# A graph network kernel: the first tile's transpose in two parts, ahead of later loads, and the first aggregation ahead of two weight folds

## The chip, the cores and the metric

One Trainium2 chip, of which one core is used. The metric is device time in microseconds (us) of one execution. TensorE is written PE, VectorE DVE, ScalarE ACT, GpSimd POOL, SyncE SP.

## What is computed

128 graphs, each with 128 nodes of 128 features and an integer adjacency matrix. The input is normalized and cut at zero, goes through three rounds of a gated graph network with one set of GRU weights, and is added to x:

```python
def _gru_cell(inp, h, w_ih, w_hh, b_ih, b_hh):
    gi = inp @ w_ih.T + b_ih
    gh = h @ w_hh.T + b_hh
    i_r, i_z, i_n = jnp.split(gi, 3, axis=-1)
    h_r, h_z, h_n = jnp.split(gh, 3, axis=-1)
    r = jax.nn.sigmoid(i_r + h_r)
    z = jax.nn.sigmoid(i_z + h_z)
    n = jnp.tanh(i_n + r * h_n)
    return (1.0 - z) * n + z * h
A = (adj != 0).astype(x.dtype)
h = jnp.maximum(_layernorm(x, axis=-1), 0.0)
for i in range(3):
    m = jnp.einsum('bnd,de->bne', h, weight[i])
    aggr = jnp.einsum('bst,bsd->btd', A, m)
    h = _gru_cell(aggr, h, w_ih, w_hh, b_ih, b_hh)
return x + h
```

## The kernel before

Four graphs make a tile of 128 x 512, four tiles a batch, eight batches. A step is one layer of one tile, 12 steps a batch, 96 in all. The kernel is written engine by engine: each engine has its own program, the order in it is written out by hand, and semaphores join them. Steps are counted t = 0, 1, ...; slot t of each engine holds its part of step t and of its neighbours. The first steps (the head) are written out, then a loop runs over batches, then a tail.

Each float32 operand of a product is split in two float16 parts, a high part and a low part (the rest), and a product is three matmuls of 128 x 512 (lines 316, 317 and 318). `nat` holds the state with nodes on the partitions, `hT` the state with features on them; both have a high part (index 0) and a low part (index 1). DMA transposes on SP's queue turn one into the other. The weights of a layer and `w_ih` are multiplied into one another at the start: `fold(l)` on PE (line 392), copied and split by ACT and DVE into `wgi` (ACT L545 and L550, DVE L762).

A step on PE: `aggregate` (L332, eight matmuls with the adjacency, into `agg_ps`), ACT and DVE split that into `aggT` (L481, L653), PE multiplies `aggT` with `wgi` and `hT` with `whh` into `r_ps`, `z_ps` and `n_ps`; ACT takes the sigmoids and the tanh (L485, L490, L495), DVE does the reset (L703) and the new state (L691, L698), POOL multiplies z with the state (L869).

In the head, for tiles 0 to 3 of the first batch:
- Loads are issued by SP and ACT. SP's order is: halves of x tiles 0 and 1 (L287), the weights for the first fold (L288), adjacency 0, the weights of folds 1 and 2 (L290), adjacency 1, x tile 3 (L236), adjacency 2 and 3 (L244); then for each tile j a wait for its low part and its transpose into `hT` (L252), for j < 2 followed by the load of x tile j of the second batch.
- DVE takes the statistics of a tile (L738, L619), POOL the inverse standard deviation `rstd` (`inverse_std`, L824 and L826), DVE from both the `shift` (L625), ACT the normalized tile (L433) and the high part (L477, for tile 0 L465), DVE the low part (L757, for tile 0 L752).
- The adjacency is cast to float16 by `head_cast`: tiles 0, 1 and 3 on DVE (L640), tile 2 on POOL (L844). DVE's cast compares with `n_ps[:, 1, :]`, which holds zeros; so PE's first product into that buffer, `hidden_n` of step 1, waits for the cast of tile 3.
- POOL adds the two parts of `hT` to a float32 state (`first_h32`, L830).

The orders that matter on two engines are

```python
inverse_std(0, 2)
head_cast(2)
inverse_std(0, 3)
first_h32(0, 0)
```

on POOL, and on DVE

```python
reset(0, 0)
shifted(0, 3).then_inc(head_shift, 1)
head_cast(3)
agg_lo(0, 1)
head_first_lo(2)
new_state(HEAD, 0, 0)
```

PE begins with `keep_warm`: matmuls whose result nobody reads, twelve at the start, four after fold 0 and four after folds 1 and 2.

Of the kernel before, what the change touches and what calls it, by code (L numbers as in the profile page):

```python
# [6 lines left out]
QUAD = 4  # L7
TILE = QUAD * P
TILES = 4
# [75 lines left out]
def gnn_program(nc, x, x_t, adj, packed, out):  # L85
# [10 lines left out]
    with ExitStack() as ctx:  # L96
# [6 lines left out]
        def sem(name):  # L103
            return ctx.enter_context(nc.semaphore(name))
# [70 lines left out]
        warm_made, relu_made, head_zero, head_shift, head_normed, head_hi, head_lo = (  # L175
            sem("warm_made"), sem("relu_made"), sem("head_zero"), sem("head_shift"), sem("head_normed"),
            sem("head_hi"), sem("head_lo"))
        head_mean, head_hidden, fold_copied = sem("head_mean"), sem("head_hidden"), sem("fold_copied")


        w_made, halves_made = sem("w_made"), sem("halves_made")
# [39 lines left out]
        def loads_to(b):  # L221
            return b * 16 + 16
# [10 lines left out]
        @block.sync  # L233
        def _(sp):
            def load_x(b, j):
                sp.dma_start(x_nat[:, j, :], x_dram[b, j]).then_inc(x_loaded[j], 16)  # L236

            def load_xt(b, j):

                wait(sp, out_stored[j], b * 16)  # L240
                sp.dma_start(x_out[:, j, :], xt_dram[b, j]).then_inc(xt_loaded[j], 16)

            def load_adj(b, j):
                sp.dma_start(adj_raw[:, j, :], adj_dram[b, j]).then_inc(adj_loaded[j], 16)  # L244

            def turn_first(b, j):
                sp.wait_ge(first_lo_ready, made_to(b, j))
                sp.sem_inc(turns_begun, 1)
                turn_into_hT(j)

            def turn_into_hT(j):
                sp.dma_start_transpose(hT[:, 0, j].rearrange("p a (q n) -> p (a q) n", q=QUAD),  # L252
                                       nat[:, 0, j].rearrange("p a f -> p (a f)")).then_inc(first_T_ready[j], 16)

            def turn(b, t):
                l, j = layer_tile(t)
                sp.wait_ge(lo_ready, turns_to(b, t))
                sp.sem_inc(turns_begun, 1)
                sp.dma_start_transpose(nat[:, l + 1, j].rearrange("p a (q n) -> p (a q) n", q=QUAD),
                                       hT[:, l + 1, j].rearrange("p a f -> p (a f)")).then_inc(nat_ready[j], 16)  # L260

            def store(kind, b, t):
                j = layer_tile(t)[1]
                if final(kind, t) or next_to_final(kind, t):
                    sp.wait_ge(h_ready, steps_to(b, t))
                else:
                    sp.wait_ge(result_ready, lasts_to(b, t))
                cols = half(0) if final(kind, t) else slice(0, TILE)
                sp.dma_start(out_dram[b + t // STEPS, j][:, cols], x_out[:, j, cols]).then_inc(out_stored[j], 16)

            def slot(kind, b, t):
                if new := due(X_LOAD_AT, kind, b, t):
                    load_x(*new)
                if new := due(ADJ_LOAD_AT, kind, b, t):
                    sp.wait_ge(adj_ready[new[1]], new[0])
                    load_adj(*new)
                if live(kind, t - 1) and last_layer(t - 1):
                    store(kind, b, t - 1)
                if new := due(FIRST_LO_AT, kind, b, t):
                    turn_first(*new)  # L280
                if live(kind, t - 1) and not last_layer(t - 1):
                    turn(b, t - 1)
                if new := due(XT_LOAD_AT, kind, b, t, ahead=0):
                    load_xt(*new)

            for j in range(2):
                sp.dma_start(x_nat[:, j, 0:TILE // 2], x_dram[0, j][:, 0:TILE // 2]).then_inc(head_x[j][0], 16)  # L287
            sp.dma_start(w_raw[:, 0:WHH_AT], packed[:, 0:WHH_AT]).then_inc(wih_loaded, 16)  # L288
            load_adj(0, 0)
            sp.dma_start(w_raw[:, W_NEXT_AT:PACKED], packed[:, W_NEXT_AT:PACKED]).then_inc(next_loaded, 16)  # L290
            load_adj(0, 1)
            load_x(0, 3)
            load_adj(0, 2)
            load_adj(0, 3)
            for j in range(TILES):
                sp.wait_ge(head_lo, parts_to(j))
                turn_into_hT(j)
                if j < 2:
                    load_x(1, j)
            for t in range(FIRST):  # L300
                slot(HEAD, 0, t)
            with sp.Fori(0, batches - 3) as b:
                for t in range(FIRST, FIRST + STEPS):
                    slot(BODY, b, t)
            for t in range(LEAD, 2 * STEPS + 1):
                slot(TAIL, batches - 2, t)
            for j in range(TILES):

                sp.wait_ge(out_stored[j], 16 * (batches + (j + 1 == TILES)))

        @block.tensor
        def _(pe):
# [21 lines left out]
                                                adj16[:, j, q, :], start=(part == 0), stop=(part == 1))  # L334
                last.then_inc(agg_made, 1)

            def hidden_r(b, t):
                l, j = layer_tile(t)
                if l == 0:
                    pe.wait_ge(first_T_ready[j], loads_to(b + t // STEPS))  # L340
                else:
                    pe.wait_ge(lo_ready, turns_to(b, t - TILES))
                wait(pe, r_ready, steps_to(b, t - 1))
                product(r_ps[:, :], whh, hT[:, l, j], 0, last=False)
# [13 lines left out]
            def slot(kind, b, t, late=False, first=False):  # L358

                if live(kind, t):  # L360
                    l, j = layer_tile(t)
                    agg = aggT[:, t % 2]
                    pe.wait_ge(agg_lo_ready, steps_to(b, t))
                    product(r_ps[:, :], wgi[:, l], agg, 0, first=False).then_inc(r_made, 1)
                    if first:
                        product(n_ps[:, t % 2, :], whh, hT[:, l, j], 2).then_inc(head_hidden, 1)
                        pe.wait_ge(fold_copied, 1)
                    wait(pe, z_ready, steps_to(b, t - 1))
                    product(z_ps[:, :], whh, hT[:, l, j], 1, last=False)
                if live(kind, t + 1):  # L370
                    aggregate(kind, b, t + 1)
                if live(kind, t):
                    product(z_ps[:, :], wgi[:, l], agg, 1, first=False).then_inc(z_made, 1)
                if live(kind, t + 1) and not late:
                    hidden_r(b, t + 1)
                if final(kind, t):
                    for part in range(2):
                        pe.wait_ge(rgh_ready, steps_to(b, t) + part)
                        product(half_n(part), wgi[:, l], agg[:, :, half(part)], 2, first=False,
                                onto=True).then_inc(n_made, 1)  # L380
                elif live(kind, t):
                    pe.wait_ge(rgh_ready, steps_to(b, t))
                    product(n_ps[:, t % 2, :], wgi[:, l], agg, 2, first=False, onto=True).then_inc(n_made, 1)
                if live(kind, t + 1) and late:
                    hidden_r(b, t + 1)
                if live(kind, t + 1):
                    hidden_n(kind, b, t + 1)

# [6 lines left out]
            def keep_warm(n):  # L395

                for _ in range(n):
                    nc.tensor.matmul(r_ps[:, :], aggT[:, 1, 1, 0:P], aggT[:, 1, 1, :], start=True, stop=True)
# [3 lines left out]
            pe.wait_ge(wih_loaded, 16)  # L402
            fold(0)
            keep_warm(WARM_FOLDED)
            pe.wait_ge(next_loaded, 16)
            fold(1)
            fold(2)
            keep_warm(WARM_FOLDED)
            aggregate(HEAD, 0, 0)
            pe.wait_ge(wlo_ready, 1)  # L410
            hidden_r(0, 0)
            pe.wait_ge(wlo_ready, 2)
            slot(HEAD, 0, 0, late=True, first=True)
            for t in range(1, TILES - 1):
# [406 lines left out]
        def _(pool):  # L821
            def inverse_std(b, j):
                pool.wait_ge(moments_ready, tiles_to(b, j))
                nc.gpsimd.tensor_tensor(var_eps[:, j, :], mean_var[:, j, :, 1], eps[:, :], ALU.add).then_inc(eps_added, 1)  # L824
                pool.wait_ge(eps_added, tiles_to(b, j))
                nc.gpsimd.tensor_tensor(rstd[:, j, :], var_eps[:, j, :], minus_half[:, :], ALU.pow).then_inc(rstd_ready, 1)  # L826

            def first_h32(b, j):
                pool.wait_ge(first_T_ready[j], loads_to(b))
                nc.gpsimd.tensor_tensor(h32[:, 0, j, :], hT[:, 0, j, 0, :], hT[:, 0, j, 1, :],  # L830
                                        ALU.add).then_inc(first_h32_ready, 1)
# [67 lines left out]
            inverse_std(0, 2)  # L899
            head_cast(2)  # L900
            inverse_std(0, 3)
            first_h32(0, 0)
            times_state(HEAD, 0, 0)
            first_h32(0, 1)
# [42 lines left out]
```

## Time and the profile before

| | us |
|---|---|
| median of 3 runs | 439.59 |
| lowest, highest | 439.14, 441.25 |
| the profiled execution, its own time | 439.43 |
| its span | 437.6 |
| PE busy | 428.1 |
| DVE, ACT, POOL busy | 344.5, 344.1, 334.7 |

The span is what the profiler's records cover; the own time is that of the same execution as measured from outside. An engine is busy while it runs instructions, with semaphores and the issuing of DMAs left out. Times in the rows count from the span's start. The page gives the granted clock of PE as nine tenths or more in each of its 40 slices.

### The profile page before, as it was taken

The page shows a single profiled execution, that of the slowest core. Times are in us where ns is not written, and L with a number is a line of the kernel's source. Part 1 is how long each engine was busy: PE and PEld are TensorE (multiplying, and loading weights), DVE is VectorE, ACT ScalarE, POOL GpSimd, SP SyncE. Part 2 cuts the span into 40 slices and gives each one's busy share as a digit, 9 for nine tenths or more (in the row PEclk, how much of TensorE's full clock was granted, in tenths as well). Part 3 has the DMA queues.
Part 4 walks back from the last instruction along what each step waited for, and adds up shares of the span by engine and source line. Part 5 has one row for each costly group of instructions (what it writes and reads, how often), then busy time and mean ns, then how long its engine had stood idle before and what let it go on. Part 6 is the DMA issues. An engine that isn't in the chain of part 4 may idle for free.

```text
span 437.6 us, 8225 instructions
## 1 busy us (share of the span) xinstructions
PE 428.1 (98%) x2528; PEld 214.2 (49%) x2528; DVE 344.5 (79%) x738; ACT 344.1 (79%) x621; POOL 334.7 (76%) x309
## 2 busy tenths in 40 slices
PE   8999999999999999999999999999999999999995
PEld 3445444454545555555555454545554545454542
DVE  6888896887978788787887878788797878776665
ACT  6877986888778887788878887788877888776764
POOL 2686699868797887887788787986879778786554
PEclk9999999999999999999999999999999999999999
DMA  8578543694428844387525864268542874345331
GB/s 258 109 170 205 108 115 93 165 221 112 117 73 193 215 98 120 82 213 185 115 76 134 220 149 104 89 167 215 120 120 72 190 208 81 99 96 109 85 74 72
DMA packets 120693, 59.59 MB, mean 136 GB/s; under 512 B 103520, under 2 KB 104544, under 8 KB 120672
## 3 DMA queue, kind: packets, MB, share of 16 engines
q1 hardware_dynamic: 119952, 58.48, 54.7%
q10 hardware_dynamic: 720, 0.86, 0.6%
q8 instruction: 10, 0.16, 0.2%
q14 instruction: 11, 0.09, 0.1%
HBM read 25.76 MB, written 8.39 MB: 78 GB/s over the span
## 4 chain that ended last, share of the span: by engine, by line
PE 87%; DVE 4%; POOL 3%; ACT 2%; DMA 2%; issue 1%; SPq 0%; DVEq 0%; POOLq 0%
PE agg_ps L332 9%; PE n_ps L316 9%; PE r_ps L316 9%; PE r_ps L318 9%; PE r_ps L317 9%; PE z_ps L318 8%; PE z_ps L317 8%; PE z_ps L316 8%; PE n_ps L318 8%; PE n_ps L317 8%; DMA w_raw<-in_packed 1%; POOL p_buf L869 1%; DMA hT<-nat 1%; DVE aggT L653 1%; DVE n_ps L703 1%
## 5 line engine op out<-in xcount | busy, mean ns | idle before, releaser
L869 POOL TENSOR_TENSOR p_buf<-z_buf,h 128x512 f32<-128x512 f32 x96 | 121.3, 1263 | 10.2 <-ACT z_buf L490 9.2
L850 POOL TENSOR_TENSOR hT<-h,hT 128x512 f16<-128x512 f32 x64 | 74.1, 1158 | 62.5 <-ACT hT L501 62.5
L691 DVE SCALAR_TENSOR_TENSOR n_ps<-z_buf,n_ps 128x512 f32<-128x512 f32 x95 | 66.0, 695 | 49.8 <-ACT n_ps L495 49.1
L495 ACT ACTIVATE n_ps<-n_ps,w_raw 128x512 f32<-128x512 f32 x95 | 62.9, 662 | 34.2 <-PE n_ps L318 34.2
L485 ACT ACTIVATE r_buf<-r_ps,bias_rz 128x512 f32<-128x512 f32 x96 | 66.0, 687 | 22.8 <-PE r_ps L318 19.5
L698 DVE TENSOR_TENSOR h<-p_buf,n_ps 128x512 f32<-128x512 f32 x94 | 64.6, 687 | 18.0 <-POOL p_buf L869 15.9
L653 DVE TENSOR_TENSOR aggT<-agg_ps,aggT 128x512 f16<-128x512 f32 x96 | 65.9, 686 | 15.2 <-ACT aggT L481 13.6
L703 DVE SCALAR_TENSOR_TENSOR n_ps<-n_ps,bias_hn,r_buf 128x512 f32<-128x512 f32 x95 | 71.6, 753 | 0.8 <-ACT r_buf L485 0.8
L490 ACT ACTIVATE z_buf<-z_ps,bias_rz 128x512 f32<-128x512 f32 x95 | 65.0, 684 | 1.5
L481 ACT ACTIVATE aggT<-agg_ps 128x512 f16<-128x512 f32 x96 | 56.3, 586 | 8.3 <-PE agg_ps L332 7.6
L332 PEld LDWEIGHTS agg_ps<-adj,nat 128*128 128x128 f16 x768 | 50.9, 98 | 22.7 <-DVE adj L640 0.2
L433 ACT ACTIVATE normed_ps<-x_nat,shift,rstd 128x128 f32<-128x128 f32 x124 | 56.0, 457 | 3.2 <-DVE shift L625 2.2
L332 PE MATMUL agg_ps<-adj,nat 128*128 128x128 f16 x768 | 58.5, 219 | 0.0
L501 ACT ACTIVATE hT<-h 128x512 f16<-128x512 f32 x64 | 40.2, 628 | 15.3 <-DVE h L698 15.3
L858 POOL TENSOR_TENSOR x_out<-h,x_out 128x512 f32<-128x512 f32 x30 | 38.2, 1273 | 15.2 <-DVE h L698 15.2
L316 PE MATMUL n_ps<-aggT,wgi 128*128 128x512 f16 x96 | 36.4, 379 | 1.5 <-DVE n_ps L703 1.5
L316 PE MATMUL r_ps<-hT,whh 128*128 128x512 f16 x96 | 36.4, 379 | 1.2 <-DMA hT<-nat 1.2
L830 POOL TENSOR_TENSOR h<-hT 128x512 f32<-128x512 f16 x32 | 37.3, 1167 | 0.0
L316 PE MATMUL r_ps<-aggT,wgi 128*128 128x512 f16 x96 | 36.4, 379 | 0.5 <-DVE wgi L762 0.3
L317 PE MATMUL r_ps<-aggT,wgi 128*128 128x512 f16 x96 | 36.4, 379 | 0.0
L318 PE MATMUL r_ps<-aggT,wgi 128*128 128x512 f16 x96 | 36.4, 379 | 0.0
L316 PE MATMUL z_ps<-hT,whh 128*128 128x512 f16 x96 | 36.4, 379 | 0.0
(103 smaller groups left out, 821.8 us busy)
## 6 DMA issues: line engine op xcount, KB each, us to landing
adj_raw<-in_adj SPq DMA_DIRECT2D x32, 256.0 KB, 3.1
x_out<-in_x_t SPq DMA_DIRECT2D x32, 256.0 KB, 2.9
out<-x_out SPq DMA_DIRECT2D x31, 256.0 KB, 2.2
x_nat<-in_x SPq DMA_DIRECT2D x29, 256.0 KB, 2.9
nat<-hT SPq DMA_TRANSPOSE x64, 3.1
hT<-nat SPq DMA_TRANSPOSE x32, 3.2
x_nat<-in_x ACTq DMA_DIRECT2D x2, 128.0 KB, 2.9
x_nat<-in_x SPq DMA_DIRECT2D x2, 128.0 KB, 2.6
```

The costliest lines, as they stand in the source:

```text
L316: nc.tensor.matmul(ps, w[:, 0, cols], h[:, 0, :], start=first, stop=False, skip_group_check=onto)
L317: nc.tensor.matmul(ps, w[:, 0, cols], h[:, 1, :], start=False, stop=False, skip_group_check=onto)
L318: return nc.tensor.matmul(ps, w[:, 1, cols], h[:, 0, :], start=False, stop=last, skip_group_check=onto)
L332: last = nc.tensor.matmul(agg_ps[:, q * P:(q + 1) * P], nat[:, l, j, part, q * P:(q + 1) * P], adj16[:, j, q, :], start=(part == 0), stop= ...
L485: nc.scalar.activation(r_buf[:, t % 2, :], r_ps[:, :], ACT.Sigmoid, bias=bias_rz[:, 0:1], scale=1 / WSCALE).then_inc(r_ready, 1)
L490: nc.scalar.activation(z_buf[:, t % 2, :], z_ps[:, :], ACT.Sigmoid, bias=bias_rz[:, 1:2], scale=1 / WSCALE).then_inc(z_ready, 1)
L653: nc.vector.tensor_tensor(aggT[:, t % 2, 1, :], agg_ps[:, :], aggT[:, t % 2, 0, :], ALU.subtract).then_inc(agg_lo_ready, 1)
L691: nc.vector.scalar_tensor_tensor(n_ps[:, p, :], z_buf[:, p, :], 1.0, n_ps[:, p, :], ALU.subtract, ALU.mult).then_inc(q_ready, 1)
L698: nc.vector.tensor_tensor(target, p_buf[:, p, :], n_ps[:, p, :], ALU.subtract).then_inc(h_ready, 1)
L703: nc.vector.scalar_tensor_tensor(n_ps[:, t % 2, :], n_ps[:, t % 2, :], bias_hn[:, :], r_buf[:, t % 2, :], ALU.add, ALU.mult).then_inc(rgh_ ...
L850: nc.gpsimd.tensor_tensor(hT[:, l + 1, j, 1, :], h32[:, l + 1, j, :], hT[:, l + 1, j, 0, :], ALU.subtract).then_inc(lo_ready, 1)
L869: made = nc.gpsimd.tensor_tensor(p_buf[:, p, cols], z_buf[:, p, cols], h32[:, l, j, cols], ALU.mult)
```

## The change

Tile 0's transpose becomes two, one for the high part and one for the low part, each behind a wait of its own, and both come ahead of the loads of x tile 3 and adjacency 2 and 3 on SP. The load of x tile 0 of the second batch goes ahead of tile 1's transpose. On PE the aggregation of tile 0 goes ahead of folds 1 and 2, and the four `keep_warm` matmuls behind those are dropped. A new semaphore, `head_turned`, counts the high part's transpose; PE's first `hidden_r` and POOL's first `first_h32` wait for it as well.

```diff
@@ -175,7 +175,7 @@
         warm_made, relu_made, head_zero, head_shift, head_normed, head_hi, head_lo = (
             sem("warm_made"), sem("relu_made"), sem("head_zero"), sem("head_shift"), sem("head_normed"),
             sem("head_hi"), sem("head_lo"))
-        head_mean, head_hidden, fold_copied = sem("head_mean"), sem("head_hidden"), sem("fold_copied")
+        head_mean, head_hidden, fold_copied, head_turned = sem("head_mean"), sem("head_hidden"), sem("fold_copied"), sem("head_turned")
 
 
         w_made, halves_made = sem("w_made"), sem("halves_made")
@@ -289,14 +289,21 @@
             load_adj(0, 0)
             sp.dma_start(w_raw[:, W_NEXT_AT:PACKED], packed[:, W_NEXT_AT:PACKED]).then_inc(next_loaded, 16)
             load_adj(0, 1)
+
+            for part, ready, done in ((0, head_hi, head_turned), (1, head_lo, first_T_ready[0])):
+                sp.wait_ge(ready, parts_to(0))
+                sp.dma_start_transpose(hT[:, 0, 0, part].rearrange("p (q n) -> p q n", q=QUAD),
+                                       nat[:, 0, 0, part]).then_inc(done, 16)
             load_x(0, 3)
             load_adj(0, 2)
             load_adj(0, 3)
-            for j in range(TILES):
+            load_x(1, 0)
+            sp.wait_ge(head_lo, parts_to(1))
+            turn_into_hT(1)
+            load_x(1, 1)
+            for j in range(2, TILES):
                 sp.wait_ge(head_lo, parts_to(j))
                 turn_into_hT(j)
-                if j < 2:
-                    load_x(1, j)
             for t in range(FIRST):
                 slot(HEAD, 0, t)
             with sp.Fori(0, batches - 3) as b:
@@ -334,9 +341,11 @@
                                                 adj16[:, j, q, :], start=(part == 0), stop=(part == 1))
                 last.then_inc(agg_made, 1)
 
-            def hidden_r(b, t):
+            def hidden_r(kind, b, t):
                 l, j = layer_tile(t)
                 if l == 0:
+                    if kind == HEAD and t == 0:
+                        pe.wait_ge(head_turned, 16)
                     pe.wait_ge(first_T_ready[j], loads_to(b + t // STEPS))
                 else:
                     pe.wait_ge(lo_ready, turns_to(b, t - TILES))
@@ -372,7 +381,7 @@
                 if live(kind, t):
                     product(z_ps[:, :], wgi[:, l], agg, 1, first=False).then_inc(z_made, 1)
                 if live(kind, t + 1) and not late:
-                    hidden_r(b, t + 1)
+                    hidden_r(kind, b, t + 1)
                 if final(kind, t):
                     for part in range(2):
                         pe.wait_ge(rgh_ready, steps_to(b, t) + part)
@@ -382,7 +391,7 @@
                     pe.wait_ge(rgh_ready, steps_to(b, t))
                     product(n_ps[:, t % 2, :], wgi[:, l], agg, 2, first=False, onto=True).then_inc(n_made, 1)
                 if live(kind, t + 1) and late:
-                    hidden_r(b, t + 1)
+                    hidden_r(kind, b, t + 1)
                 if live(kind, t + 1):
                     hidden_n(kind, b, t + 1)
 
@@ -402,13 +411,12 @@
             pe.wait_ge(wih_loaded, 16)
             fold(0)
             keep_warm(WARM_FOLDED)
+            aggregate(HEAD, 0, 0)
             pe.wait_ge(next_loaded, 16)
             fold(1)
             fold(2)
-            keep_warm(WARM_FOLDED)
-            aggregate(HEAD, 0, 0)
             pe.wait_ge(wlo_ready, 1)
-            hidden_r(0, 0)
+            hidden_r(HEAD, 0, 0)
             pe.wait_ge(wlo_ready, 2)
             slot(HEAD, 0, 0, late=True, first=True)
             for t in range(1, TILES - 1):
@@ -899,6 +907,7 @@
             inverse_std(0, 2)
             head_cast(2)
             inverse_std(0, 3)
+            pool.wait_ge(head_turned, 16)
             first_h32(0, 0)
             times_state(HEAD, 0, 0)
             first_h32(0, 1)
```

## Rows read from the trace of the kernel before

**Rows 1.** PE's waits from 44 to 400 us: total, times, longest

```profile
PE n_ps L316 <- DVE n_ps L703: 1.5, 2, 1.0
```

**Rows 2.** Time line of PE: start, us, line, output and inputs, idle before

```profile
9.52 0.81 PE L392 MATMUL normed_ps<-w_raw 128*128 128x384 f32 x2
...
11.03 0.61 PE L332 MATMUL agg_ps<-adj,nat 128*128 128x128 f16 x8
12.44 0.38 PE L316 MATMUL r_ps<-hT,whh 128*128 128x512 f16 x1 [0.81 <-DMA hT<-nat]
...
13.52 0.39 PE L316 MATMUL r_ps<-aggT,wgi 128*128 128x512 f16 x1 [0.27 <-DVE wgi L762]
...
17.93 0.10 PEld L316 LDWEIGHTS n_ps<-hT,whh 128*128 128x128 f16 x1 [0.40 <-DVE adj L640]
...
22.32 0.39 PE L316 MATMUL r_ps<-hT,whh 128*128 128x512 f16 x1 [0.37 <-DMA hT<-nat]
```

**Rows 3.** Time line of SP's queue, the issues of the head

```profile
3.54 0.53 SPq L236 DMA_DIRECT2D x_nat<-in_x  x1
4.11 1.07 SPq L244 DMA_DIRECT2D adj_raw<-in_adj  x2
7.84 1.34 SPq L252 DMA_TRANSPOSE hT<-nat  x1
9.23 0.57 SPq L236 DMA_DIRECT2D x_nat<-in_x  x1
11.08 1.24 SPq L252 DMA_TRANSPOSE hT<-nat  x1
...
19.10 5.00 SPq L252 DMA_TRANSPOSE hT<-nat  x2
```

**Rows 4.** Time line of DVE in the head

```profile
8.46 0.69 DVE L640 TENSOR_TENSOR adj<-adj_raw,n_ps 128x512 f16<-128x512 int32 x1
...
10.40 0.66 DVE L757 TENSOR_TENSOR nat<-normed_ps,nat 128x512 f16<-128x512 f32 x1
12.31 0.69 DVE L653 TENSOR_TENSOR aggT<-agg_ps,aggT 128x512 f16<-128x512 f32 x1 [1.25 <-ACT aggT L481]
12.91 0.55 DVE L762 SCALAR_TENSOR_TENSOR wgi<-fold_ps,wgi 128x384 f16<-128x384 f32 x1
...
16.16 1.11 DVE L625 SCALAR_TENSOR_TENSOR shift<-mean_var,rstd 128x4 f32<-128x4 f32 x1
17.20 0.67 DVE L640 TENSOR_TENSOR adj<-adj_raw,n_ps 128x512 f16<-128x512 int32 x1
```

**Rows 5.** Time line of POOL in the head

```profile
11.82 1.94 POOL L844 TENSOR_SCALAR adj<-adj_raw 128x512 f16<-128x512 int32 x1
14.81 0.20 POOL L824 TENSOR_TENSOR var_eps<-mean_var,eps 128x4 f32<-128x4 f32 x1 [1.05 <-DVE mean_var L619]
15.09 1.04 POOL L826 TENSOR_TENSOR rstd<-var_eps,minus_half 128x4 f32<-128x4 f32 x1
16.10 1.16 POOL L830 TENSOR_TENSOR h<-hT 128x512 f32<-128x512 f16 x1
```

**Rows 6.** Time line of ACT in the head

```profile
6.15 1.28 ACT L465 ACTIVATE nat<-x_nat,rstd 128x128 f16<-128x128 f32 x4
...
9.56 0.60 ACT L477 ACTIVATE nat<-normed_ps 128x512 f16<-128x512 f32 x1
```

**Rows 7.** The transposes into hT (L252), whole trace, issue to landing

```profile
DMA to landing us min/median/max: 3.1/3.2/4.5
```

**Rows 8.** The page, DMA issues: KB each, median us to landing

```profile
adj_raw<-in_adj SPq DMA_DIRECT2D x32, 256.0 KB, 3.1
...
x_nat<-in_x SPq DMA_DIRECT2D x29, 256.0 KB, 2.9
```

**Rows 9.** Tile adj_raw, 0 to 30 us, issue to landing

```profile
DMA to landing us min/median/max: 3.4/6.3/6.6
```

**Rows 10.** Line L625: durations in ns, minimum, median, maximum

```profile
L625 DVE SCALAR_TENSOR_TENSOR shift<-mean_var,rstd x31: 152/156/1200, 7.7 to 372.5; 128x4 f32<-128x4 f32 x31
```

## The prediction

> **What bounds the kernel now.** I read the page first, then who waits for whom on PE, then the time lines of PE, POOL, DVE, SP and ACT over the first 25 us, the only stretch that the change touches. The profiled execution took 439.43 us, 437.6 of them span; the median of the runs shown is 439.59, so what I work out on the trace is added to 439.43, and 0.16 for the median. By the page PE is busy for 98% of the span. From 44 to 400 us it waits 1.5 us in all, in two waits [rows 1]. So the body runs at PE's own pace, and a change in the head reaches the end by as much as it moves PE at the moment where the head's last wait is over.
>
> That moment is 22.32, when PE gets the transposed tile 2 after idling 0.37 [rows 2]. In the head the reader is to see four places. PE is idle 0.81 before 12.44, for tile 0's transposed state; it goes on to wgi at 13.52 after 0.27 more; at 17.93 it is held by DVE's L640, the cast of adjacency tile 3; and at 22.32 by tile 2's transpose [rows 2]. The change works on the first two. The other two hang on something else. Follow the chain back from 22.32: the transpose was issued at 19.10 [rows 3]; ahead of it DVE had to do tile 2's low part, agg_lo(0,1) and the cast of tile 3 begun at 17.20, all behind the tiny L625 (shift of tile 3), which began at 16.16 and took 1.11 us [rows 4]; L625 waited for rstd of tile 3, from POOL at 15.09 + 1.04 = 16.13 [rows 5]. I call that moment R. PE resumes at R + 6.19 (22.32 - 16.13), and the cast ends at R + 1.74 (17.20 + 0.67 - 16.13). PE came to the cast with hardly a gap, and to the transpose 0.37 early, so from 17.9 on the head runs at DVE's pace and R sets it. The question is therefore what the change does to R.
>
> **The change: what it gives PE early.** The aggregation of tile 0 goes ahead of two folds. Before it began at 11.03 [rows 2]; it needs tile 0's low part and the cast of adjacency tile 0, done at 8.46 + 0.69 = 9.15 [rows 4]. So it runs at 9.2 to 9.8, and the two folds, 0.81 each [rows 2], end near 11.3. ACT can copy the aggregate as soon as it has tile 1's high part, 9.56 + 0.60 = 10.16 [rows 6], and DVE takes agg_lo(0,0) after its 10.40 + 0.66 = 11.06 [rows 4], then split_wgi: 0.60 to its start (12.91 - 12.31) and 0.55 for itself [rows 4], wgi at 12.2. PE used it at 13.52 [rows 2]: 1.3 us earlier. The four keep_warm matmuls behind the folds are dropped; PE would only run them while it waits for wgi. In front of the aggregation PE is idle from 8.6 to 9.2, no longer than the 0.81 after which the matmul at 12.44 took 0.38 like the later ones [rows 2]; I cost it at nothing.
>
> The transpose of tile 0 is split. In before it was issued at 7.84 behind three loads issued from 3.54 to 5.18 [rows 3] and landed after 4.5 us, the longest of 32 whose median is 3.2 [rows 7]; I put the 1.3 us more down to those loads. Now the high part is issued when ACT has written it, 6.15 + 1.28 = 7.43 [rows 6], and the low part behind it. The trace has no transpose of half the size. Its issue takes SP between 0.43 (a plain load's row) and 1.24 (a full one) [rows 3]; I take 0.83, halfway, as a full one moves twice as much. The low part goes out at 8.3 and lands at about 11.1 (the pair as one: 7.43 + 3.2 + 0.4 for a second start), in any case between 10.6 and 12. PE comes from the folds at 11.3, does three matmuls, and waits for wgi at 12.2. So PE's slot 0 starts 1.3 us early, and as DVE's reset, the cast of tile 1 and ACT's sigmoid come early too, PE would reach the cast at 16.6.
>
> **What it puts off.** SP stands still from 3.5 to 7.43. Queued behind that wait are x tile 3, adjacency tiles 2 and 3 and x(1,0), four DMAs. By SP's rows, 0.57 for the first after a transpose and 0.44 for the next ones [rows 3]: low part 8.3 to 9.15, x tile 3 at 9.2, adjacency 2 at 9.8, adjacency 3 at 10.3, x(1,0) at 10.7, then tile 1's transpose at 11.2, in before 11.08 [rows 3]. Who waits:
> x tile 3 lands 3.0 later (such loads have medians of 2.9 and 3.1 [rows 8]), at 12.2. DVE is free for its stats at 12.2 too, behind split_wgi, which it finished at 13.46 before [rows 4]: nothing.
> Adjacency 2 is cast by POOL ahead of inverse_std of tile 3. Before, POOL cast it at 11.82 and stood idle 1.05 us afterwards [rows 5]. Now it lands at 9.8 + 3.0 = 12.8. From there R is fixed: 1.94 for the cast, 0.28 to the start of the power, 1.04 for it [rows 5], 3.26 in all: R = 16.06, against 16.13. A step of -0.07.
> Adjacency 3 lands at 13.3, needed at 16: nothing. Tile 1's transpose has four loads ahead, so it lands after 4.5 like tile 0's did, 15.7; PE would ask for it near 16 and in any case waits for the cast at R + 1.74 = 17.8. Nothing; without that cover it would be some tenths.
> The new wait of POOL on head_turned is over at 10, six us before POOL comes to it.
>
> **Sum.** The 1.3 us that PE wins are spent waiting at the cast of tile 3, and 22.32 becomes 16.06 + 6.19 = 22.25. 439.43 - 0.07 + 0.16 = 439.5. The unknowns bound R. Issue at 0.43 instead of 0.83 moves adjacency 2 forward by 0.8: R 15.3, -0.9. Issue at 1.24 and a landing 0.4 slower move it back by 1.2: R 17.3, +1.1. As the far end, the slowest adjacency load of the first 30 us landed after 6.6 us [rows 9], which would give 9.8 + 6.6 + 3.26 = 19.7, +3.5. It had a full queue ahead; now two half transposes and one load are. I take the near value.
>
> **The lock.** L625 reads and writes four numbers per partition. Its 31 instances take between 152 and 1200 ns, and the median is 156 [rows 10]. The one at 16.16 lay under POOL's L830, begun at 16.10 and 1.16 long [rows 5], and ended with it: DVE stood blocked for 0.96 of its 1.11 us. The Trainium skill (SBUF — State Buffer, "Who interferes with whom") says that a DVE instruction with two SBUF inputs and a GpSimd instruction that reads SBUF exclude each other for the whole instruction, and that issue order decides who blocks. By that rule, the trace agrees: L625 took 1.11 us under L830. By that rule the sum would be 0.96 us smaller if DVE came first. In the change the same R starts both, as POOL has both semaphores of L830 long before; so POOL comes first again, and I keep R + 6.19.
>
> **Rivals.**
> A, the forecast: R moves between -0.9 and +1.1, time 438.7 to 440.7, likeliest 439.5. 0.66.
> B, DVE takes the port first at R: its chain is 0.96 shorter and the cast ends at R + 0.8; PE's own work from there to the wait took 22.32 - 0.37 - 17.93 = 4.02, less than what DVE and the transpose take, so the whole is kept: 439.52 - 0.96 = 438.6. For it: POOL now has one wait more ahead of L830, and the starts were 0.06 apart. Against it: that wait is long over. 0.10.
> C, slower: adjacency 2 lands late because the transposes and x tile 3 hold the DMA engines. Each us past 12.87 (16.13 - 3.26) is a us of the kernel. By the 4.5 us that a transfer behind three others took it lands at 14.3, R = 17.6, 441.0; it decides for more than 0.5% from a landing at 15.1 on. For it: PE, DVE and POOL all hang on it through R. Against: the queue in front is then shorter than in before. 0.17, of which 0.06 beyond 0.5%.
> D, PE's gain is kept whole: 439.59 - 1.3 = 438.3. It would need R at 14.9, so adjacency 2 landed at 11.6, 1.8 us after its issue, which no load did, unless B comes with it. 0.07.
> That the split doesn't get tile 0 out earlier (landing at 12.3 as before) costs nothing: PE would reach the cast at 17.3, still before 17.8. It is part of A.
>
> **Numbers.** 0.5% is 2.2 us, about what a measurement tells from no change. A, B and D lie within it, and C mostly; a cause that I don't see gets 0.04 at the fast side. Faster 0.04, same 0.90, slower 0.06. The range takes in B and all but the far part of C: 438.3 to 440.9.
>
> **What would show it.** PE's first L332 near 9.2; its matmuls at 12.2 instead of 13.5; a new idle stretch of PE of about 1 us before its n_ps matmul at 17.8, released by DVE's L640; POOL's cast of adjacency 2 near 12.8 with no idle between it and L824 afterwards; L625 of tile 3 again over 1 us; PE resuming near 22.25. I am wrong if the half transposes issue as slowly as full ones, if the loads behind them land in under 2 or over 4 us, or if L625 isn't blocked.

## The result: 0.24% slower, through the later landing of one load

The changed kernel takes 440.88 us (median of 20 runs, 440.63 to 441.58), the kernel before in the same session 439.76 (20 runs): a ratio of 1.0024, 95% interval [1.0013, 1.0035], or 1.1 us. No change was forecast, with 439.5 as the likeliest time; 440.88 lies at the upper edge of the stated range, 438.3 to 440.9. The profiled execution took 440.71 us, 438.9 of them span. Ratios, here and below, leave out the few executions that ran over 1.5% above their kernel's fastest, and differ by up to 0.1% from the quotient of two medians.

The chain of work that ended last, of the changed kernel, in order of time (start, us, what):

```profile
6.50 1.29 ACT nat L473 x4
7.80 1.30 SPq L295
9.11 0.05 issue
9.16 1.25 SPq L295
10.41 0.04 issue
10.46 0.58 SPq L236
11.03 0.05 issue
11.08 2.93 DMA adj_raw<-in_adj
...
14.21 1.94 POOL adj L852
16.14 0.17 POOL var_eps L832
...
16.39 1.05 POOL rstd L834
...
17.47 0.04 DVE shift L633
17.50 1.00 issue
18.50 0.68 DVE adj L648
19.17 0.60 DVE aggT L661
19.77 0.61 DVE nat L765
20.40 3.19 DMA hT<-nat
```

The whole loss can be read here. ACT has the high part of tile 0 at 7.8; then come two issues of half transposes on SP, 1.30 and 1.25 us long, the load of x tile 3, and at 11.08 that of adjacency 2. It lands, POOL casts it for 1.94 us and takes the inverse deviation; R, its end, is 16.39 + 1.04 = 17.43. In the kernel before R was 16.13 [rows 5]. Behind R everything is as it was: the shift blocked for a us, the cast of adjacency 3, agg_lo, the low part, the transpose at 20.40, in before 19.10 [rows 3].

PE's time line of the changed kernel, the lines that answer to [rows 2]:

```profile
9.44 0.62 PE L339 MATMUL agg_ps<-adj,nat 128*128 128x128 f16 x8 [1.65 <-DVE adj L648]
...
11.75 0.38 PE L323 MATMUL r_ps<-hT,whh 128*128 128x512 f16 x1 [0.35 <-DMA hT<-nat]
...
12.40 0.39 PE L323 MATMUL r_ps<-aggT,wgi 128*128 128x512 f16 x1
...
15.28 0.62 PE L339 MATMUL agg_ps<-adj,nat 128*128 128x128 f16 x8 [0.76 <-DVE adj L648]
...
18.13 0.39 PE L323 MATMUL r_ps<-hT,whh 128*128 128x512 f16 x1 [0.93 <-DMA hT<-nat]
...
19.23 0.39 PE L323 MATMUL n_ps<-hT,whh 128*128 128x512 f16 x1 [0.28 <-DVE adj L648]
...
23.64 0.39 PE L323 MATMUL r_ps<-hT,whh 128*128 128x512 f16 x1 [0.40 <-DMA hT<-nat]
```

PE does start on wgi at 12.40, 1.1 us earlier than before (13.52), and gives it back in waits of 0.76, 0.93 and 0.28 us. It resumes behind the last one at 23.64, in before at 22.32: 1.32 later, 1.30 of it from R. From 44 to 400 us its waits are those of [rows 1]:

```profile
PE n_ps L323 <- DVE n_ps L711: 1.5, 2, 1.0
```

SP's queue of the changed kernel, to compare with [rows 3], and below it the line of the split transposes (ns, minimum, median, maximum):

```profile
7.80 2.61 SPq L295 DMA_TRANSPOSE hT<-nat  x2
10.46 0.58 SPq L236 DMA_DIRECT2D x_nat<-in_x  x1
11.08 0.90 SPq L244 DMA_DIRECT2D adj_raw<-in_adj  x2
12.03 0.43 SPq L236 DMA_DIRECT2D x_nat<-in_x  x1
12.50 1.39 SPq L252 DMA_TRANSPOSE hT<-nat  x1
```

```profile
L295 SPq DMA_TRANSPOSE hT<-nat x2: 1253/1278/1304, 7.8 to 9.2; - x2
```

A whole transpose takes SP 1.24 to 1.34 us in [rows 3]. Half of one takes the same.

Of the 1.30 us on R, 0.35 us is the x tile from which the chain above starts, and which happened to land later in this execution: DVE's first statistics begin at 3.64, before at 3.29, and over the 14 profiles of this study anywhere from 3.20 to 3.64. That part is no effect of the change. R of the kernel before has a scatter of its own, since its chain starts elsewhere, from the weights for fold 0:

```profile
1.65 5.10 DMA w_raw<-in_packed
```

They land at 6.75; then follow PE's folds, its warm matmuls and the aggregation, and the split of `agg_ps` by ACT and DVE. Only behind that and wgi come DVE's statistics of tile 3, for which POOL stood idle 1.05 us [rows 5]. The early aggregation takes this chain off R, and the late load of adjacency 2 puts a longer one in its place.

### The profile page after: what moved, and what is told of

Same layout as the page of the kernel before. It is cut to its first block, busy times and chain, and to the rows that moved or that the text cites. A ratio compares the mean times of both kernels' runs of the same rounds, so it can differ in the third digit from the quotient of the medians.

```text
span 438.9 us, 8219 instructions
## 1 busy us (share of the span) xinstructions
PE 426.3 (97%) x2524; PEld 213.3 (49%) x2524; DVE 344.2 (78%) x738; ACT 344.2 (78%) x621; POOL 334.7 (76%) x309
## 4 chain that ended last, share of the span: by engine, by line
PE 85%; DVE 4%; POOL 3%; ACT 2%; DMA 2%; issue 1%; SPq 1%; POOLq 0%; DVEq 0%
PE agg_ps L339 9%; PE n_ps L323 9%; PE r_ps L323 9%; PE r_ps L325 9%; PE r_ps L324 9%; PE z_ps L325 8%; PE z_ps L324 8%; PE z_ps L323 8%; PE n_ps L325 8%; PE n_ps L324 8%; POOL p_buf L877 1%; DMA hT<-nat 1%; DMA adj_raw<-in_adj 1%; DMA x_nat<-in_x 1%; DVE n_ps L711 1%
## 5 line engine op out<-in xcount | busy, mean ns | idle before, releaser
L661 DVE TENSOR_TENSOR aggT<-agg_ps,aggT 128x512 f16<-128x512 f32 x96 | 65.9, 686 | 14.0 <-ACT aggT L489 12.4
L866 POOL TENSOR_TENSOR x_out<-h,x_out 128x512 f32<-128x512 f32 x30 | 38.1, 1272 | 15.1 <-DVE h L706 15.1
L323 PE MATMUL n_ps<-hT,whh 128*128 128x512 f16 x96 | 36.3, 378 | 0.3 <-DVE adj L648 0.3
```

The source lines that it names most:

```text
L323: nc.tensor.matmul(ps, w[:, 0, cols], h[:, 0, :], start=first, stop=False, skip_group_check=onto)
L661: nc.vector.tensor_tensor(aggT[:, t % 2, 1, :], agg_ps[:, :], aggT[:, t % 2, 0, :], ALU.subtract).then_inc(agg_lo_ready, 1)
```

## The experiments

All were timed beside the kernel before on the same chip, whose median was between 439.28 and 439.77. Line numbers in the rows are those of each kernel: DVE's shift is L625 in the kernel before and L633 in the changed one. The theory: R sets the head, and the change moves R through the landing of adjacency 2, because two transpose issues of full length stand ahead of it. Rivals: the idle of PE and the dropped warm matmuls; the split itself; tile 1's late transpose.

| kernel | us | ratio to before, 95% | R | tile 2's transpose, issued, PE resumes |
|---|---|---|---|---|
| before | | 1 | 16.13 | 19.10, 22.32 |
| changed | 440.88 | 1.0024 [1.0013, 1.0035] | 17.43 | 20.40, 23.64 |
| changed, again | 441.06 | 1.0024 [1.0009, 1.0040] | 17.57 | 20.53, 23.64 |
| transpose whole | 440.15 | 1.0012 [0.9997, 1.0028] | 16.44 | 19.40, 22.59 |
| loads first | 439.15 | 0.9991 [0.9980, 1.0002] | 15.93 | 19.04, 22.83 |
| aggregation only | 439.23 | 0.9997 [0.9988, 1.0006] | 15.13 | 18.34, 22.14 |
| rstd first | 439.97 | 1.0013 [1.0004, 1.0022] | 15.94 | 18.43, no wait |
| two loads on ACT | 438.97 | 0.9976 [0.9955, 0.9996] | 15.26 | 18.23, 21.73 |
| the same, POOL yields | 438.98 | 0.9981 [0.9962, 0.9999] | 15.13 | 17.59, 21.73 |
| before, POOL yields | 439.71 | 1.0002 [0.9977, 1.0028] | 16.91 | 19.48, 23.41 |
| in pieces | 442.30 | 1.0056 [1.0038, 1.0075] | 18.52 | 21.48, 24.61 |
| two loads on ACT, whole | 438.64 | 0.9977 [0.9962, 0.9993] | 15.74 | 18.70, 22.08 |
| adjacency 2 on ACT | 439.33 | 0.9988 [0.9975, 1.0001] | 15.66 | 18.62, 21.88 |
| yields, transpose held | 438.92 | 1.0000 [0.9986, 1.0014] | 15.51 | 18.49, 22.27 |

R and the times behind it are from one execution each and carry the scatter of the first loads. In five of them the weights for fold 0 came late: PE began fold 0 at 7.50 to 7.93, in the others at 5.72 to 7.25. Four of the five (loads first; before, POOL yields; two loads on ACT, whole; transpose held) took 0.45 to 0.77 us longer than their kernel's median, so their times in the last two columns are higher than those of a usual execution. The fifth, the changed kernel again, took its median.

**Transpose whole, in its new place.**

```diff
-            for part, ready, done in ((0, head_hi, head_turned), (1, head_lo, first_T_ready[0])):
-                ...
+            sp.wait_ge(head_lo, parts_to(0))
+            turn_into_hT(0)
```

> Edit on the changed kernel: tile 0's transpose whole again, but still ahead of the later loads and with the early aggregation. Theory (the second issue of 1.3 us delays adjacency 2, and R, the moment at which rstd of tile 3 is there, sets the head): SP issues one transpose from about 7.9 to 9.2, x tile 3 at 9.2, adjacency 2 at 9.8, so R is 16.1 to 16.4 instead of 17.43, and the time 439.7 to 440.0, 1.0 us below the changed kernel. Rival (the loss comes from the idle stretch of PE before the first aggregation and the dropped warm matmuls, or from tile 1's late transpose): R may move, the time stays near 440.9.

SP's queue of this kernel:

```profile
7.78 1.34 SPq L252 DMA_TRANSPOSE hT<-nat  x1
9.17 0.57 SPq L236 DMA_DIRECT2D x_nat<-in_x  x1
9.78 0.92 SPq L244 DMA_DIRECT2D adj_raw<-in_adj  x2
...
11.21 1.26 SPq L252 DMA_TRANSPOSE hT<-nat  x1
```

The load of adjacency 2 goes out at 9.78 instead of 11.08, R falls to 16.44, PE resumes 1.05 earlier. R and the time, 440.15, both came out a little above what was expected. The ratio falls from 1.0024 to 1.0012, about half of the loss; the intervals overlap, so the size is not sharp. PE idles 1.13 us before its first aggregation here, and it has no warm matmuls either: these rivals would have kept the time where it was. Tile 1's transpose is not cleared by this kernel, as it came earlier too (issued at 11.21 instead of 12.50). What speaks against it are the rows of the changed kernel: PE took tile 1's transpose at 18.13 and had to wait again at 19.23, for the cast of adjacency 3, which hangs on R.

**Loads first**, the split and the early aggregation kept:

```diff
+            load_x(0, 3)
+            load_adj(0, 2)
+            load_adj(0, 3)
             for part, ready, done in ((0, head_hi, head_turned), (1, head_lo, first_T_ready[0])):
                 ...
-            load_x(0, 3)
-            load_adj(0, 2)
-            load_adj(0, 3)
```

> Edit on the changed kernel: the loads of x tile 3 and adjacency 2 and 3 go ahead of the two half transposes again; the split and the early aggregation stay. Theory: POOL casts adjacency 2 near 11.9, DVE takes the statistics of tile 3 at 12.3 and R is about 15.1; DVE would let PE go at 21.3, PE's own path from tile 0's transpose (landing 12.5 to 13) at 21.6 to 21.9. Time 0.4 to 0.8 below before, 439.0 to 439.4. Rival (the split itself is what costs): 440.5 or more.

R is 15.93 and the time 1.4 us below that of the changed kernel (1.0024 to 0.9991), with the split in place. So the split costs nothing by itself that this time shows: it costs by what stands behind it. In this execution the weights came late (fold 0 at 7.64), which is why R isn't 15.1.

**Aggregation only**, on the kernel before:

```diff
+            aggregate(HEAD, 0, 0)
             pe.wait_ge(next_loaded, 16)
             fold(1)
             fold(2)
-            keep_warm(WARM_FOLDED)
-            aggregate(HEAD, 0, 0)
```

> Edit on the kernel before: only PE's reordering (aggregation of tile 0 ahead of folds 1 and 2, the four warm matmuls behind them dropped); SP's order and the whole transpose as before. Theory: wgi at 12.2, tile 0's transpose lands at 12.3 as before, so PE starts on wgi at 13.1 instead of 13.5 and is at the wait on the adjacency cast at 17.5; R falls from 16.13 to about 15.1, since DVE takes the statistics of tile 3 a us earlier and POOL's cast of adjacency 2 ends at 13.8. Time 0.4 to 0.8 below before, 439.0 to 439.4. Rival (PE's early part is worth nothing, or the idle stretch ahead of the aggregation costs clock): 439.8 or more.

R is 15.13 as expected, and the transpose of tile 2 goes out 0.76 earlier than in before. R itself came a full us earlier, and the transpose not, because R no longer sets it alone: it now follows ACT's high part of tile 2, behind PE's and ACT's work on tile 0, whose transpose landed at 12.4, 4.7 us after its issue. And PE resumes only 0.18 earlier: tile 2's transpose lands 3.8 us after its issue instead of 3.2. The time, 0.9997, shows no gain that can be told from none. More on this below.

**Inverse deviation first**, on the changed kernel:

```diff
-            head_cast(2)
             inverse_std(0, 3)
+            head_cast(2)
```

> Edit on the changed kernel: POOL takes inverse_std of tile 3 ahead of the cast of adjacency 2. Theory: R no longer waits for adjacency 2, it follows the moments of tile 3 (14.6) by 1.3: R at 15.9 to 16.0, and DVE's shift of tile 3 takes 0.15 us, since it is not started together with a POOL instruction of two inputs; then tile 1's transpose, landed at 18.1, becomes what PE waits for, and PE resumes at 22.8 instead of 23.6: time 440.0 to 440.2, 0.7 to 0.9 below the changed kernel. Rival (the late loads cost through something other than R, or through PE): no change, 440.9.

The time is as expected and the reason is not. R is 15.94, and tile 1's transpose is no bound: PE uses it at 16.95 without a wait. The wait goes elsewhere, as POOL's p of step 0 (z times the state, which DVE needs for the new state) is now behind the cast. The shift took 0.57 us, not 0.15, though POOL was in a cast with one input; the last section comes back to it. DVE and PE of this kernel:

```profile
15.96 0.57 DVE L633 SCALAR_TENSOR_TENSOR shift<-mean_var,rstd 128x4 f32<-128x4 f32 x1 [0.16 <-POOL rstd L834]
...
20.48 0.69 DVE L706 TENSOR_TENSOR h<-p_buf,n_ps 128x512 f32<-128x512 f32 x1 [1.48 <-POOL p_buf L877]
```

```profile
21.90 0.39 PE L323 MATMUL n_ps<-aggT,wgi 128*128 128x512 f16 x1 [1.10 <-DVE n_ps L711]
```

DVE waits 1.48 us for POOL's p_buf, and PE 1.10 for DVE behind it.

**Pieces**: the high part in two transposes of 128x256, the low part as it was.

```diff
+            for piece in range(2):
+                sp.dma_start_transpose(hT[:, 0, 0, 0, half(piece)].rearrange("p (q n) -> p q n", q=2),
+                                       nat[:, 0, 0, 0, half(piece)]).then_inc(head_turned, 16)
```

> Edit on the changed kernel: the high part's transpose in two pieces of 128x256, the low part's as it is; three transposes instead of two. If an issue costs the same whatever its size, SP takes about 1.25 for each: the load of adjacency 2 goes out at 12.3 instead of 11.08, R is 1.2 later, near 18.7, and the time 442.0. If the half's 1.30 was a floor plus a share for its size, the pieces take 0.7 to 1.0 each, adjacency 2 is 0.2 to 0.7 later than in the changed kernel, and the time 441.1 to 441.6.

```profile
7.66 2.57 SPq L295 DMA_TRANSPOSE hT<-nat  x2
10.27 1.26 SPq L298 DMA_TRANSPOSE hT<-nat  x1
11.58 0.58 SPq L236 DMA_DIRECT2D x_nat<-in_x  x1
12.20 0.91 SPq L244 DMA_DIRECT2D adj_raw<-in_adj  x2
```

The two pieces take 1.24 and 1.28 us, the half 1.26. An issue costs about the same for 128x256, 128x512 and 128x1024 elements. R is 18.52, 1.09 later than with two issues, and the time 1.4 us above the changed kernel's. This is the cause, varied in one direction here and in the other with the transpose whole.

**Two loads on ACT's queue**, on the changed kernel, taken from SP:

```diff
             act.dma_start(x_nat[:, 2, :], x_dram[0, 2]).then_inc(x_loaded[2], 16)
+            act.dma_start(x_nat[:, 3, :], x_dram[0, 3]).then_inc(x_loaded[3], 16)
+            act.dma_start(adj_raw[:, 2, :], adj_dram[0, 2]).then_inc(adj_loaded[2], 16)
```

> Edit on the changed kernel: the loads of x tile 3 and adjacency 2 are issued by ACT behind its own loads at 2.6 us, no longer by SP behind the half transposes; split, early aggregation and the rest stay. Theory (all that the change loses is the landing of these two through R): statistics of tile 3 at 12.3, POOL's cast of adjacency 2 at 12.1, R about 15.3 instead of 17.43, PE resumes near 21.5 (22.1 if the transpose of tile 2 takes 3.8 us, as in two of the experiments) instead of 23.64; time 438.8 to 439.4. Rival (the transposes or the idle PE cost by themselves): 440 or more.

POOL and PE of this kernel:

```profile
12.04 1.94 POOL L852 TENSOR_SCALAR adj<-adj_raw 128x512 f16<-128x512 int32 x1
13.95 0.20 POOL L832 TENSOR_TENSOR var_eps<-mean_var,eps 128x4 f32<-128x4 f32 x1
14.22 1.04 POOL L834 TENSOR_TENSOR rstd<-var_eps,minus_half 128x4 f32<-128x4 f32 x1
```

```profile
12.04 0.38 PE L321 MATMUL r_ps<-hT,whh 128*128 128x512 f16 x1 [0.65 <-DMA hT<-nat]
...
21.73 0.39 PE L321 MATMUL r_ps<-hT,whh 128*128 128x512 f16 x1 [0.66 <-DMA hT<-nat]
```

R is 15.26 and PE resumes at 21.73, 1.9 earlier than in the changed kernel; the time is 2.1 us lower (1.0024 to 0.9976), with split, early aggregation, idle PE and all. It is 0.24% faster than the kernel before. With the two loads out from behind the half transposes all of the loss is gone, and more. ACT pays with its table load, which begins at 3.59 instead of 2.62, in time it had to spare up to its first use of tile 0.

**Adjacency 2 alone on ACT's queue**, x tile 3 left behind the half transposes:

```diff
             act.dma_start(x_nat[:, 2, :], x_dram[0, 2]).then_inc(x_loaded[2], 16)
+            act.dma_start(adj_raw[:, 2, :], adj_dram[0, 2]).then_inc(adj_loaded[2], 16)
```

> Edit on the changed kernel: only adjacency 2's load is issued by ACT; x tile 3's stays on SP behind the half transposes. Theory: POOL casts adjacency 2 at 12.1 to 14.0, then waits for the moments of tile 3 (14.6, since x tile 3 lands at 13.3), so R is 15.9 to 16.0, as in the kernel before; time 439.6 to 440.1, that is 0.8 to 1.2 below the changed kernel, with 1 us more to be had from x tile 3. Rival (x tile 3's lateness counts as much as adjacency 2's): little below the changed kernel, 440.5.

439.33, below what was expected, and R 15.66: x tile 3 landed at 12.97, in the changed kernel at 13.37. Most of the gain is adjacency 2's; R is 0.4 us later than with both loads on ACT.

**The same two loads on ACT, transpose whole:**

```diff
+            act.dma_start(x_nat[:, 3, :], x_dram[0, 3]).then_inc(x_loaded[3], 16)
+            act.dma_start(adj_raw[:, 2, :], adj_dram[0, 2]).then_inc(adj_loaded[2], 16)
...
+            sp.wait_ge(head_lo, parts_to(0))
+            turn_into_hT(0)
```

> The changed kernel with the loads of x tile 3 and adjacency 2 on ACT's queue, and tile 0's transpose whole again. Theory (a half transpose takes as long to issue as a whole one, so the split only delays the low part): the whole is issued at 7.8 and lands near 11.1, where the split kernels have the low part at 11.7 to 12.0; R is about 15.3 as with the split, and the time the same as with the split on ACT's queue, 438.7 to 439.2. Rival (the early high part is worth something): 0.3 or more above that.

438.64, ratio 0.9977 against 0.9976 with the split: no difference. The whole transpose, expected at 11.1, landed at 12.4, 4.4 us after its issue; the low part of the split is there at 12.0. The 0.4 us are worth nothing, as R sets the head in both. This kernel, the one with the split, and the one in which POOL yields (below) are the fastest of the study by their ratios; their intervals lie below 1.

**The changed kernel again**, with no edit, beside these two:

> The changed kernel once more, as it is, beside the two others on the same chip: 1.1 us above before, R near 17.3.

The same 1.0024.

**POOL yields.** Two kernels, one made from that with two loads on ACT, one from the kernel before; in both POOL waits for DVE's shift of tile 3:

```diff
             inverse_std(0, 3)
+            pool.wait_ge(head_shift, 3)
             first_h32(0, 0)
```

> The former one, and POOL waits for DVE's shift of tile 3 before it begins first_h32 of tile 0. Theory: L633 of tile 3 takes 0.15 us instead of about 1.1, the cast of adjacency 3 ends at R + 0.8, the transpose of tile 2 goes out at 17.4, PE resumes at 20.9 to 21.3; time 438.3 to 438.9, about 0.5 below the former. Rival (the 1.1 us of that instruction have nothing to do with POOL): L633 stays at 1.1, no difference from the former.

> Edit on the kernel before: POOL waits for DVE's shift of tile 3 before first_h32 of tile 0, nothing else. Theory (two-input instructions of DVE and POOL exclude each other, and POOL came first by 0.06): L625 at 16.16 takes 0.15 us, the cast of adjacency 3 ends at 16.9; PE's own path (17.86 + 4.02 = 21.88) then sets its resumption instead of 22.32: time 0.4 below before. Rival (L625 is long for another reason): it stays at 1.1, time unchanged or, as POOL starts later, 0.1 to 0.2 above.

DVE of the two kernels, in this order:

```profile
15.16 0.16 DVE L633 SCALAR_TENSOR_TENSOR shift<-mean_var,rstd 128x4 f32<-128x4 f32 x1 [0.20 <-POOL rstd L834]
```

```profile
16.94 0.16 DVE L625 SCALAR_TENSOR_TENSOR shift<-mean_var,rstd 128x4 f32<-128x4 f32 x1
```

The shift takes 0.16 us in both, 1.11 in before [rows 4] and in the changed kernel (17.47). So the block is shown. The Trainium skill (SBUF — State Buffer, "Who interferes with whom") has such two instructions exclude each other for the whole instruction, by issue order; the traces agree, 1.11 us with POOL first and 0.16 with DVE first. But the time didn't follow: 0.9981 against 0.9976, and 1.0002 against 1. For one, the 0.95 us saved on the shift don't reach the transpose whole. It goes out 2.46 us behind R instead of 2.97, as DVE's low part of tile 2 now waits for ACT's high part:

```profile
16.86 0.69 DVE L765 TENSOR_TENSOR nat<-normed_ps,nat 128x512 f16<-128x512 f32 x1 [0.34 <-ACT nat L483]
```

For another, the transpose of tile 2 goes out 0.64 us earlier than in the kernel with the loads on ACT, and PE resumes at the same 21.73: the transpose lands after 4.1 us. In the kernel made from before it went out 2.57 us behind R, and landed after 3.9. R was 16.91 there, as the weights came late (fold 0 at 7.60).

**Transpose held.** That landing is 3.1 to 3.3 us in most profiles, 3.5 in one, and 3.7 to 4.1 in four (loads first, aggregation only, and the two with the yield). In these four it was issued ahead of POOL's first_h32 of tile 1, in most of the others behind its start (with the inverse deviation first it lay inside that of tile 0, and landed after 3.1). So I held it:

```diff
                 sp.wait_ge(head_lo, parts_to(j))
+                if j == 2:
+                    sp.wait_ge(p_ready, 1)
                 turn_into_hT(j)
```

> The kernel with x tile 3 and adjacency 2 on ACT's queue and POOL yielding to DVE's shift, and SP holds the transpose of tile 2 until POOL has made p of step 0 (about 18.0), 0.45 us later than it could go out. In the traces so far that transpose landed 3.7 to 4.1 us after an issue that fell ahead of POOL's next first_h32, and 3.1 to 3.5 after an issue behind its start. If the order against POOL is the cause: landing 3.1 to 3.5 after an issue at 18.05, PE resumes at 21.2 to 21.6, and the time is 438.5 to 438.9, at or a little below the kernel without the wait, though a transfer starts later. If it is not: landing stays at 4.1, PE resumes at 22.1, and the time is 0.4 above, 439.3.

SP, POOL and PE of this kernel:

```profile
18.49 4.30 SPq L252 DMA_TRANSPOSE hT<-nat  x2
```

```profile
18.36 1.16 POOL L840 TENSOR_TENSOR h<-hT 128x512 f32<-128x512 f16 x1
```

```profile
22.27 0.39 PE L323 MATMUL r_ps<-hT,whh 128*128 128x512 f16 x1 [1.15 <-DMA hT<-nat]
```

It goes out behind the start of first_h32 and still takes 3.7 us. The theory falls. The ratio is 1.0000, against 0.9981 without the hold. What lengthens this transpose stays open. What the DMA engines moved, in 40 slices of 0.1 us, for before (from 20.0) and aggregation only (from 19.2):

```profile
GB/s 82 0 20 138 210 230 210 225 184 100 36 13 207 297 292 287 173 0 0 0 0 0 0 164 82 0 0 0 0 0 0 0 0 0 110 210 225 220 205 192
```

```profile
GB/s 0 0 0 84 212 220 220 218 215 302 195 184 205 174 118 41 8 8 8 8 10 241 34 0 0 0 0 82 0 0 0 0 0 0 0 0 0 23 146 228
```

In the first the transpose comes in two bursts, from 20.2 to 21.7; in the second it runs in one, from 19.5 to 20.8, and a rest of 8 GB/s goes on for half a us.

## Why the prediction was wrong

The mechanism held and one term of the sum was too small, enough to turn no change into a loss.

- "From 17.9 on the head runs at DVE's pace and R sets it": right. R went from 16.13 to 17.43 and PE's resumption from 22.32 to 23.64. R + 6.19 was forecast behind it; it was R + 6.21. This holds as long as R is late: in the kernels aggregation only and loads first the chain ran through tile 0's transpose, PE and ACT to tile 2's high part instead.
- "Its issue takes SP between 0.43 (a plain load's row) and 1.24 (a full one) [rows 3]; I take 0.83, halfway, as a full one moves twice as much": this step failed. A half takes 1.25 to 1.30, and the pieces showed the same for a quarter. Two issues make that 0.9 us too little in the sum. The prediction had named this as a sign of being wrong. Its lower bound, 0.43, is what the loads issued ahead of 3.54 took; the least in [rows 3] is 0.53. Rows of one size can't say how a cost goes with size, and the likeliest value should have been the row of the same instruction, not a mean with a plain load's. With 1.24 the prediction's own sum was R 16.9 and 440.3. Of the 0.55 us from there to 17.43, 0.37 is the start of the first issue, 7.80 instead of 7.43 by the late x tile, and 0.13 the landing of adjacency 2.
- The landing of adjacency 2: forecast 3.0 after its issue; POOL began 3.13 after it. From there to R 3.22, forecast 3.26.
- x tile 3, costed at nothing: missed with the same term. DVE waited 0.96 us for it. It isn't on the path as long as adjacency 2 is later.
- Tile 1's transpose: forecast for 15.7, landed at 18.1, 5.6 us after its issue at 12.50 behind four loads (the load of x tile 0 of the second batch stood ahead of it in the kernel before too, at 9.23 in [rows 3]). PE waited 0.93 for it. The cover named, the cast of adjacency 3, held: PE came to the cast and waited 0.28 more. It was a near thing.
- PE's gain: wgi used at 12.40, forecast 12.2; tile 0's low part landed near 11.7, forecast 11.1. A half landed 2.5 us after its issue, where a whole one takes 3.2 at the median [rows 7]; this gave part of the second issue back. The new idle stretch of about 1 us came as three, together 1.97.
- The lock (L625 of tile 3 over 1 us again, POOL first): right, 1.11 us. Rival B did not come.
- Rival C, slower by a late adjacency 2, is what happened: it was there for POOL at 14.2, and C had 14.3, and 441.0 as the time, a tenth outside the range. Its reason, full DMA engines, was not the cause: the landing took no longer than usual, the issue came late. The forecast's other end, 440.7, had the right reason, and I gave the middle.

## What to carry to other kernels

Count the transposes of a queue by instructions, not by bytes: splitting one to let half of it go early puts a second full issue, 1.25 to 1.30 us here, in front of everything behind it. Before moving a wait ahead of loads, follow each load to its last consumer in the queues of the other engines; here a cast on an engine that seemed to have a us to spare set the end. And work gained ahead of a join that another chain sets is spent waiting there.

## What the runs showed of the hardware

- The issue of a DMA transpose takes SP about as long at every size tried: the median of a profile is 1.23 to 1.28 us at 128x1024 float16 elements (single ones up to 2.44), at 128x512 it took 1.25 to 1.30, at 128x256 1.24 and 1.28. From issue to landing the halves of the changed kernel took less than a whole one:

```profile
DMA to landing us min/median/max: 2.5/2.5/2.5
```

- POOL's cast (TENSOR_SCALAR, one input, 1.94 us) blocks DVE's two-input shift too, but only for its first 0.62 us: in the aggregation-only kernel the shift of tile 2 began 0.21 behind the cast and took 0.41, and in the kernel with the inverse deviation first it began 0.05 behind and took 0.57. In before it met the cast's last 0.38 us and took 0.15. The Trainium skill (SBUF — State Buffer, "Who interferes with whom") has the two exclude each other for the whole instruction; for this cast the measurement decides. DVE and POOL of the aggregation-only kernel:

```profile
12.12 0.41 DVE L624 SCALAR_TENSOR_TENSOR shift<-mean_var,rstd 128x4 f32<-128x4 f32 x1
```

```profile
11.91 1.94 POOL L843 TENSOR_SCALAR adj<-adj_raw 128x512 f16<-128x512 int32 x1
```
- The landing of one and the same transpose, tile 2's, varied between 3.1 and 4.1 us after its issue with small changes around it. In five kernels it took 0.5 to 0.9 us more than in before, and what they had won ahead of it went there.
